# Order of the vector work, register loads and weight tiles in a 16-expert feed-forward stage

## The chip, the cores and the metric

The kernel runs on one core of one Trainium2 chip. The metric is the device time of one execution in microseconds (us); the median of three executions is given. The engines are PE (TensorE: matmuls; PEld is its weight load), DVE (VectorE), ACT (ScalarE), POOL (GpSimd) and SP (SyncE, which here only starts transfers). Each engine works through its own list of instructions in order and meets the others at semaphores.

## The reference, cut to what matters

A chain of blocks is applied to x (8 x 128 x 32 x 32): group norm and attention, a convolution block, a causal attention, a feed-forward block with 16 experts, a second attention with a scan, and a gated expert block. The change touches only the feed-forward block with 16 experts. For each of the 8192 tokens (rows of 128 values) the two experts with the highest router scores are used:

```python
router_logits = x @ router_w.T                       # 8192 x 16
top_vals, top_idx = jax.lax.top_k(router_logits, 2)
weights = jax.nn.softmax(top_vals, axis=-1)
combine = combine.at[jnp.arange(T)[:, None], top_idx].set(weights)
def step(acc, ew):                                   # over the 16 experts
    wg, wu, wd, ce = ew                              # 128x256, 128x256, 256x128
    hid = jax.nn.silu(x @ wg) * (x @ wu)
    y = hid @ wd
    return (acc + ce[:, None] * y, None)
```

## The kernel before, in words

The 16-expert block is three functions, one after another, with a barrier between them. `moe_route` normalises the tokens, picks two experts for each, and scatters each token's row (128 values, its number and its first expert) by indirect transfers on POOL's queue into `d_xs`, sorted by expert. It also loads the router and expert weights on SP's queue at its start (L1169 to L1170), for which PE waits (`m.loaded`, 48) before its loop over the 8 batches. At its end DVE works out a table for 144 tiles of 128 sorted rows: `m.row`, where a tile's rows begin, and `m.expert`, which weights it needs.

`moe_experts` goes through the 144 tiles (`TILES`). The work on tile n is: SP loads the rows into `xg` (a ring of 6 buffers); PE transposes them (`turn`, tile name `me_xTp`); DVE copies the result to SBUF (`copy_in`, `me_xT`); PE multiplies by the gate and up weights of the tile's expert (`gate_up_mm`, 512 columns, `me_gu`); ACT applies silu to the gate half (`silu_gate`, `me_silu`); DVE multiplies by the up half (`gated`, `me_hid`); PE transposes (`turn_hidden`, `me_hTp`); ACT copies (`copy_hidden`, `me_hT`); PE multiplies by the down weights (`down_mm`, `me_yp`); DVE copies the result out (`copy_out`, `me_y`) and works out the address of each row (`address`, `me_dest`); POOL scatters. Everything between `xg` and `y` has two buffers.

The order is written out by hand and is software-pipelined. In iteration n PE does `gate_up_mm(n)`, `turn(n + 1)`, `turn_hidden(n - 1)`, `down_mm(n - 2)`; DVE does `copy_in(n + 1)`, `gated(n)`, `address(n - 2)`, `copy_out(n - 2)`; ACT does `silu_gate(n)`, `copy_hidden(n - 1)`. The matmul `gate_up_mm(n)` waits for `x_out`, which `copy_in(n)` raises.

Two engines need numbers of the table in registers. SP loads 16 row positions at once, every 16 tiles (`GROUP`), and may start the load of tile n only once `turn(n - 6)` and `address(n - 6)` are done. PE loads one number for each tile (`place`, L1435), between `turn(n + 1)` and `turn_hidden(n - 1)`: the column at which the expert's weights begin in `m.w`, which holds gate, up and down weights of an expert side by side (768 values). Each register load is three kinds of instructions of the engine's sequencer: TENSOR_LOAD (one for all the numbers), then FUSED_REGOPS and SEQ_ASSERT for each number. At its end `moe_combine` reads the scattered results back.

Of the kernel before, what the change touches and what calls it, by code (L numbers as in the profile page):

```python
# [15 lines left out]
ALU = mybir.AluOpType  # L16
# [3 lines left out]
B, C, T = 8, 128, 1024  # L20
N = B * T
P = 128
# [104 lines left out]
class Semaphores:  # L127

    def __init__(self, nc, tag):  # L130
        self.nc, self.tag, self.taken = nc, tag, []
# [947 lines left out]
NE, FF = 16, 256  # L1079
RS = N + P  # L1080
TILES = 144
# [4 lines left out]
class Moe:  # L1086

    def __init__(self, nc, ctx, d_xs, d_ys):
        def sb(name, shape, dt=F32):  # L1090
            return ctx.enter_context(nc.sbuf_tensor("m_" + name, shape, dt))

        self.xs, self.ys = d_xs, d_ys
        self.w_router = sb("w_router", [P, NE])
        self.w = sb("w", [P, NE, 3 * FF])
        self.weight = sb("weight", [P, 2, B, NT])
        self.expert_f = sb("expert_f", [P, TILES])
        self.expert = sb("expert", [P, TILES], I32)
        self.row = sb("row", [P, TILES], I32)
        sem = Semaphores(nc, "m_")  # L1100
        ctx.callback(sem.give_back)
        self.loaded, self.scattered = sem("loaded"), sem("scattered")

def moe_route(nc, t, m, router, gate_up, down):

    with ExitStack() as ctx:
# [58 lines left out]
        with nc.Block() as block:  # L1166
            @block.sync
            def _(sp):
                for dst, src in ((m.w_router[:, :], router), (m.w[:, :, 0:2 * FF], gate_up), (m.w[:, :, 2 * FF:3 * FF], down)):  # L1169
                    sp.dma_start(dst, src).then_inc(m.loaded, 16)  # L1170

            @block.gpsimd
# [80 lines left out]
            def _(dve):  # L1253
# [97 lines left out]
                dve.tensor_tensor(begun[:, :, :], past[:, :, :], tiles[:, :].unsqueeze(1).to_broadcast([P, TILES, NE]),  # L1351
                                  ALU.mult).then_inc(table, 1)
                dve.wait_ge(table, 7)
                dve.tensor_scalar(m.expert[:, :], m.expert_f[:, :], float(NE - 1), float(3 * FF), ALU.min, ALU.mult)
                dve.scalar_tensor_tensor(iota_r[:, :], m.expert_f[:, :], float(RS), iota_r[:, :], ALU.mult, ALU.add)
                dve.tensor_reduce(first[:, :], begun[:, :, :], AX_X, ALU.add).then_inc(table, 1)
                dve.wait_ge(table, 8)
# [24 lines left out]
def moe_experts(nc, t, m):  # L1382

    with ExitStack() as ctx:
        def sb(name, shape, dt=F32):
            return ctx.enter_context(nc.sbuf_tensor("me_" + name, shape, dt))
# [4 lines left out]
        def psum(name, n):  # L1391
            return ctx.enter_context(nc.psum_tensor("me_" + name, [P, n], F32))

        XR, YR, GROUP = 6, 6, 16
        xg = [sb(f"xg{i}", [P, ROW]) for i in range(XR)]
        xT = [sb(f"xT{i}", [P, P]) for i in range(2)]
# [6 lines left out]
        gu_ps = [psum(f"gu{i}", HALF) for i in range(2)]  # L1403
# [8 lines left out]
        with nc.Block() as block:  # L1412
            @block.sync
            def _(sp):
                for n in range(TILES):
                    if n % GROUP == 0:
                        rows = nc.values_load_multi_w_load_instructions(
                            m.row[0:1, n:n + GROUP], engines=(mybir.EngineType.SP,), min_val=0, max_val=NE * RS)[1]
                    if n >= XR:
                        sp.wait_ge(turned, n - XR + 1)  # L1420
                        sp.wait_ge(dest_done, n - XR + 1)
                    sp.dma_start(xg[n % XR][:, :], m.xs[bass.ds(rows[n % GROUP], P), :]).then_inc(x_in[n % XR], 16)

            @block.tensor
            def _(pe):
                def turn(n):
                    pe.wait_ge(x_in[n % XR], 16 * (n // XR + 1))
                    if n >= 2:
                        pe.wait_ge(x_out, n - 1)
                    pe.transpose(xT_ps[n % 2][:, 0:P], xg[n % XR][:, 0:P], t.mat("ident")).then_inc(turned, 1)  # L1430

                weights = m.w[:, :, :].rearrange("p e f -> p (e f)")

                def place(n):
                    return nc.values_load_multi_w_load_instructions(  # L1435
                        m.expert[0:1, n:n + 1], engines=(mybir.EngineType.PE,), min_val=0, max_val=(NE - 1) * 3 * FF)[1][0]

                def gate_up_mm(n, at):
                    pe.wait_ge(x_out, n + 1)
                    if n >= 2:  # L1440
                        pe.wait_ge(hid_done, n - 1)
                    pe.matmul(gu_ps[n % 2][:, :], xT[n % 2][:, :], weights[:, bass.ds(at, 2 * FF)],
                              start=True, stop=True).then_inc(mm_g, 1)

                def turn_hidden(n):
                    pe.wait_ge(hid_done, n + 1)
                    if n >= 2:
                        pe.wait_ge(h_out, n - 1)
                    for f in range(2):
                        tr = pe.transpose(hT_ps[n % 2][:, f * P:(f + 1) * P], hid[n % 2][:, f * P:(f + 1) * P], t.mat("ident"))  # L1450
                    tr.then_inc(h_turned, 1)

                def down_mm(n, at):
                    pe.wait_ge(h_out, n + 1)
                    if n >= 2:
                        pe.wait_ge(y_out, n - 1)
                    for f in range(2):
                        mm = pe.matmul(y_ps[n % 2][:, 0:P], hT[n % 2][:, f * P:(f + 1) * P],
                                       weights[:, bass.ds(at + (2 * FF + f * P), P)], start=f == 0, stop=f == 1)
                    mm.then_inc(mm_d, 1)  # L1460

                turn(0)
                at = [place(0)]
                for n in range(TILES + 2):
                    if n < TILES:
                        gate_up_mm(n, at[n])
                    if n + 1 < TILES:
                        turn(n + 1)
                        at.append(place(n + 1))
                    if 1 <= n <= TILES:  # L1470
                        turn_hidden(n - 1)
                    if n >= 2:
                        down_mm(n - 2, at[n - 2])

            @block.vector
            def _(dve):
                def copy_in(n):
                    dve.wait_ge(turned, n + 1)
                    if n >= 2:
                        dve.wait_ge(mm_g, n - 1)  # L1480
                    dve.tensor_copy(xT[n % 2][:, :], xT_ps[n % 2][:, 0:P]).then_inc(x_out, 1)  # L1481

                def address(n):
                    dve.wait_ge(x_in[n % XR], 16 * (n // XR + 1))
                    if n >= YR:
                        dve.wait_ge(y_sent[n % YR], 16 * (n // YR))
                    x = xg[n % XR]
                    dve.scalar_tensor_tensor(dest[n % YR][:, :], x[:, P + 1:P + 2], m.expert_f[:, n:n + 1], x[:, P:P + 1],
                                             ALU.not_equal, ALU.add).then_inc(dest_done, 1)

                def gated(n):
                    dve.wait_ge(silu_done, n + 1)
                    if n >= 2:
                        dve.wait_ge(h_turned, n - 1)
                    dve.tensor_tensor(hid[n % 2][:, :], gu_ps[n % 2][:, FF:2 * FF], silu[n % 2][:, :], ALU.mult
                                      ).then_inc(hid_done, 1)

                def copy_out(n):
                    dve.wait_ge(mm_d, n + 1)
                    if n >= YR:  # L1500
                        dve.wait_ge(y_sent[n % YR], 16 * (n // YR))
                    dve.tensor_copy(y[n % YR][:, :], y_ps[n % 2][:, 0:P]).then_inc(y_out, 1)

                copy_in(0)
                for n in range(TILES + 2):
                    if n + 1 < TILES:
                        copy_in(n + 1)
                    if n < TILES:
                        gated(n)
                    if n >= 2:  # L1510
                        address(n - 2)
                        copy_out(n - 2)
# [1016 lines left out]
def layout(inputs):  # L2529
# [3 lines left out]
    w = i["L0_conv_qkv_w"].reshape(HEADS, 3, HD, C).transpose(1, 0, 2, 3).reshape(3, C, C)  # L2533
# [13 lines left out]
    gate_up = np.stack([i["L2_ffn_gate_w"], i["L2_ffn_up_w"]]).transpose(2, 1, 0, 3).reshape(C, -1)  # L2547
    down = i["L2_ffn_down_w"].reshape(NE, 2, P, C).transpose(2, 0, 1, 3).reshape(P, -1)
    w3 = np.concatenate([i["L3_attn_wq"], i["L3_attn_wk"], i["L3_attn_wv"]], 1)
    wo = np.zeros((P, 2, P), np.float32)  # L2550
    for h in range(HEADS):
# [2 lines left out]
            "ffn_gate": i["L3_ffn_gate_weight"].reshape(C, NEX),  # L2554
            "ffn_experts": np.ascontiguousarray(i["L3_ffn_experts"].transpose(1, 0, 2)),
            "router": np.ascontiguousarray(i["L2_ffn_router_w"].T),
            "gate_up": np.ascontiguousarray(gate_up.reshape(C, NE, 2 * FF)), "down": np.ascontiguousarray(down.reshape(P, NE, FF)),
            "vecs": np.ascontiguousarray(np.stack([vec[n] for n in VECS], 1)),
            "mats": np.ascontiguousarray(np.concatenate([mats[n] for n in MATS], 1))}

# [13 lines left out]
```

## Time and profile before

| | us |
|---|---|
| median of 3 executions | 4191.67 |
| lowest and highest | 4191.07, 4192.05 |
| profiled execution, its own time | 4191.07 |
| span of its trace | 4189.4 |
| routing stage (1439.6 to 1672) | about 233 |
| expert stage, from the first transfer (1678.2) to the last scatter's issue (1966.2) | about 288 |

Times inside the trace are counted from the start of its span. The stages were told apart by the lines of their first and last instructions. The share of busy time of an engine says nothing by itself; in the expert stage it matters which wait ends last ahead of each matmul.

### The profile page before, as it was taken

How to read it: one execution, taken by the hardware profiler on the slowest of the kernel's cores; microseconds unless marked ns; L12 is line 12 of the kernel's file. 1: busy time of each engine (PE TensorE's matmuls, PEld its weight loads, DVE VectorE, ACT ScalarE, POOL GpSimd, SP SyncE). 2: the span in 40 equal slices, each digit the busy share in tenths (PEclk: the TensorE clock that was granted, in tenths of full speed). 3: DMA queues.
4: the chain of work that ended last, by engine and by line, in shares of the span. 5: the costliest groups of instructions: out<-in, count | busy, mean ns of one | idle time of the engine just before them, and what ended most of it. 6: DMA issues, size and time to landing. Idle time of an engine off the chain costs nothing. (4 is left out here: it accounts for less than half of the span.)

```text
span 4189.4 us, 131358 instructions
## 1 busy us (share of the span) xinstructions
PE 3399.6 (81%) x54119; PEld 2118.1 (51%) x54119; DVE 3088.5 (74%) x7658; ACT 1871.6 (45%) x4392; POOL 1096.2 (26%) x1947
## 2 busy tenths in 40 slices
PE   5999999998769740897468999999778999998519
PEld 1222222222347540565337778877457788876414
DVE  7776777773866561455677999999778999997477
ACT  1555566666234300333336665555346655554200
POOL 1000110000000066454016543332145643332000
PEclk6999999999879855898559999999679999999559
DMA  6033222110000111223200000000000000000118
GB/s 139 1 53 52 52 53 50 39 21 10 0 1 1 61 47 46 60 68 96 86 6 10 9 9 9 9 9 6 4 8 10 14 9 9 9 4 8 46 62 301
DMA packets 102447, 155.93 MB, mean 37 GB/s; under 512 B 17060, under 2 KB 63017, under 8 KB 101824
## 3 DMA queue, kind: packets, MB, share of 16 engines
q1 hardware_dynamic: 87616, 120.28, 11.3%
q0 software_dynamic: 13088, 23.06, 1.9%
q8 instruction: 434, 7.11, 0.7%
q10 hardware_dynamic: 1152, 4.19, 0.2%
q14 instruction: 157, 1.29, 0.1%
HBM read 103.21 MB, written 45.30 MB: 35 GB/s over the span
## 5 line engine op out<-in xcount | busy, mean ns | idle before, releaser
L2057 ACT ACTIVATE s_E<-s_Y,s_M 128x9 f32<-128x9 f32 (+38 forms) x2048 | 656.7, 393 | 624.7 <-DVE s_M L1970 622.9
L343 DVE TENSOR_REDUCE half_max<-bm 128x1 f32<-128x512 f32 x1024 | 653.0, 685 | 226.5 <-PE bm L264 222.4
L1871 PE MATMUL g_x<-s_ik,s_iqm 128*32 128x1 f32 (+63 forms) x16384 | 673.2, 280 | 25.5 <-DVE g_o L1953 11.6
L455 ACT ACTIVATE E<-sc 128x1024 f32<-128x1024 f32 x512 | 521.3, 1025 | 356.6 <-PE sc L278 344.9
L1965 DVE SCALAR_TENSOR_TENSOR s_Y<-s_Y,g_x 128x9 f32<-128x9 f32 (+38 forms) x2048 | 576.2, 281 | 47.3 <-PE g_x L1871 1.2
L1883 PE MATMUL g_p<-mats,s_E 128*128 128x128 f32 x3072 | 449.2, 283 | 42.4 <-ACT s_E L2057 38.8
L264 PE MATMUL bm<-ks,qs 96*128 96x512 bf16 x1024 | 415.2, 408 | 75.4 <-DVE half_max L343 44.3
L1871 PEld LDWEIGHTS g_x<-s_ik,s_iqm 128*32 128x32 f32 x16384 | 392.1, 116 | 151.9 <-issue 74.7
L1883 PEld LDWEIGHTS g_p<-mats,s_E 128*128 128x128 f32 x3072 | 339.8, 144 | 108.9 <-ACT s_E L2057 64.9
L264 PEld LDWEIGHTS bm<-ks,qs 96*128 96x128 bf16 x1024 | 99.1, 97 | 549.8 <-DVE half_max L343 459.3
L1970 DVE TENSOR_REDUCE s_M<-s_Y 128x4 f32<-128x8 f32 (+56 forms) x512 | 350.7, 685 | 0.3
L278 PE MATMUL sc<-qs,ks 98*128 98x512 bf16 x1024 | 309.4, 385 | 1.2 <-ACT E L455 0.2
L1981 DVE TENSOR_TENSOR resid<-g_p,s_W 128x512 f32<-128x512 f32 x384 | 263.2, 685 | 60.0 <-PE g_p L1883 56.2
L1981 DVE TENSOR_TENSOR s_prob<-g_p,s_W 128x512 f32<-128x512 f32 x384 | 262.9, 685 | 39.7 <-PE g_p L1883 36.4
L292 PE MATMUL acc<-E,vx 128*32 128x512 f32 x2048 | 275.9, 611 | 0.3 <-ACT E L455 0.3
L1896 PE MATMUL g_o<-s_prob,s_iv 128*17 128x32 f32 x12288 | 245.8, 244 | 6.8 <-issue 6.8
L1896 PE MATMUL g_o<-resid,s_iv 128*17 128x32 f32 x12288 | 245.7, 244 | 1.5 <-issue 1.5
L1896 PEld LDWEIGHTS g_o<-s_prob,s_iv 128*17 128x17 f32 x12288 | 218.6, 115 | 20.1 <-issue 9.2
L1896 PEld LDWEIGHTS g_o<-resid,s_iv 128*17 128x17 f32 x12288 | 218.8, 115 | 12.7 <-issue 2.3
L2105 POOL TENSOR_TENSOR s_iqm<-xnp,s_head_mask 128x152 f32<-128x152 f32 x512 | 213.5, 448 | 29.4 <-PE g_x L1871 28.1
L2150 POOL TENSOR_TENSOR s_tmp<-s_tmp 128x256 f32<-128x256 f32 x128 | 94.1, 735 | 418.0 <-DVE s_tmp L2002 417.2
L1481 DVE COPY me_xT<-me_xTp 128x128 f32<-128x128 f32 x144 | 42.0, 292 | 208.3 <-PE me_xTp L1430 208.3
(353 smaller groups left out, 5238.2 us busy)
## 6 DMA issues: line engine op xcount, KB each, us to landing
e_spread<-d_gate SPq DMA_DIRECT2D x64, 512.0 KB
d_parts<-parts SPq DMA_DIRECT2D x8, 1536.0 KB, 5.9
qs<-d_parts SPq DMA_DIRECT2D x96, 128.0 KB, 8.2
ks<-d_parts SPq DMA_DIRECT2D x96, 128.0 KB, 12.2
me_xg<-d_xs SPq DMA_DIRECT2D x144, 65.0 KB, 1.9
mc_yb<-d_ys SPq DMA_DIRECT2D x8, 1024.0 KB, 5.7
resid<-in_x SPq DMA_DIRECT2D x8, 512.0 KB, 7.9
rden<-d_den POOLq DMA_DIRECT2D x16, 256.0 KB, 4.0
```

What stands on the lines that cost most here:

```text
L264: pe.matmul(bm[n % 2][:, :], qs[u % RING][0:KROWS, h, tile * P:(tile + 1) * P], ks[u % RING][0:KROWS, h, k * HALF:(k + 1) * HALF], start=T ...
L278: mm = pe.matmul(sc[n % 2][:, j * HALF:(j + 1) * HALF], ks[u % RING][:, h, s0:s0 + P], qs[u % RING][:, h, th * HALF:(th + 1) * HALF], star ...
L292: mm = pe.matmul(acc[32 * h:32 * h + 32, :], vx[b % 2][:, 2 * sp + j, HG * hg + h, :], E[:, G % 2, h, j * HALF:(j + 1) * HALF], start=(sp ...
L343: dve.tensor_reduce(half_max[n // SETS % 2][:, idx // 2, idx % 2:idx % 2 + 1], bm[n % 2][:, :], AX_X, ALU.max).then_inc(max_done, 1)
L455: act.activation(E[:, G % 2, h, :], sc[n % 2][:, :], ACT.Exp, scale=0.25).then_inc(exp_done, 1)
L1871: mm = pe.matmul(x_ps[u % 3][32 * b:32 * (b + 1), rho % 2, 0:n + 1], iqm[n // WINDOW % 2][:, b, x0:x0 + D, :], s.ik[:, b, rho, 0:n + 1], s ...
L1883: tr = pe.transpose(p_ps[i % 2][:, rho, :], E[:, m % 2, rho, jt * P:(jt + 1) * P], t.mat("ident"))
L1896: mm = pe.matmul(o_ps[g // NB][32 * h4:32 * h4 + HD + 1, g % NB, rho:ROWS:D, :], s.iv[:, rho, jt, hh, :], prob[c % 2][:, :, jt, rho, g // ...
L1965: dve.scalar_tensor_tensor(Y[:, at % (D * YR), 1:2 + n], Y[:, (at - 1) % (D * YR), c0:c0 + n + 1], 1 / TAU, x_ps[u % 3][:, rho % 2, 0:n + ...
L1970: dve.tensor_reduce(M[:, D - 1 + D * m:D - 1 + D * (m + 1)], Y[:, D * (m % YR):D * (m % YR + 1), 0:2 + m], AX_X, ALU.max, negate=True).the ...
L1981: dve.tensor_tensor(prob[c % 2][:, m % CHUNK, jt, :, :, :, :].rearrange("p r b i h -> p (r b i) h"), p_ps[i % 2][:, :, :].rearrange("p r ( ...
L2057: act.activation(E[:, m % 2, rho, 0:m + 1], Y[:, D * (m % YR) + rho, 1:2 + m], ACT.Exp, bias=M[:, D - 1 + D * m + rho:D + D * m + rho]).th ...
```

## The change

It makes three edits in the 16-expert block. The weight tile `m.w` is split into two tiles, `w_gu` (gate and up) and `w_down`, each loaded as whole rows. PE's register loads are taken in groups of 16 tiles at the head of an iteration (n = 0, 16, ..., 128) in place of one for each tile, and hold the expert's number, from which the column is worked out where it is used. On DVE `gated(n)` is placed ahead of `copy_in(n + 1)`.

```diff
-        self.w = sb("w", [P, NE, 3 * FF])
+        self.w_gu = sb("w_gu", [P, NE * 2 * FF])
+        self.w_down = sb("w_down", [P, NE * FF])
...
-                for dst, src in ((m.w_router[:, :], router), (m.w[:, :, 0:2 * FF], gate_up), (m.w[:, :, 2 * FF:3 * FF], down)):
+                for dst, src in ((m.w_router[:, :], router), (m.w_gu[:, :], gate_up), (m.w_down[:, :], down)):
...
-                dve.tensor_scalar(m.expert[:, :], m.expert_f[:, :], float(NE - 1), float(3 * FF), ALU.min, ALU.mult)
+                dve.tensor_scalar(m.expert[:, :], m.expert_f[:, :], float(NE - 1), None, ALU.min)
...
-                def place(n):
-                    return nc.values_load_multi_w_load_instructions(
-                        m.expert[0:1, n:n + 1], engines=(mybir.EngineType.PE,), min_val=0, max_val=(NE - 1) * 3 * FF)[1][0]
...
-                    pe.matmul(gu_ps[n % 2][:, :], xT[n % 2][:, :], weights[:, bass.ds(at, 2 * FF)],
+                    pe.matmul(gu_ps[n % 2][:, :], xT[n % 2][:, :], m.w_gu[:, bass.ds(expert * (2 * FF), 2 * FF)],
...
-                                       weights[:, bass.ds(at + (2 * FF + f * P), P)], start=f == 0, stop=f == 1)
+                                       m.w_down[:, bass.ds(expert * FF + f * P, P)], start=f == 0, stop=f == 1)
...
+                experts = []
                 turn(0)
-                at = [place(0)]
                 for n in range(TILES + 2):
+                    if n % GROUP == 0 and n < TILES:
+                        experts = experts[-2:] + list(nc.values_load_multi_w_load_instructions(
+                            m.expert[0:1, n:n + GROUP], engines=(mybir.EngineType.PE,), min_val=0, max_val=NE - 1)[1])
+                        head = n - len(experts) + GROUP
                     if n < TILES:
-                        gate_up_mm(n, at[n])
+                        gate_up_mm(n, experts[n - head])
                     if n + 1 < TILES:
                         turn(n + 1)
-                        at.append(place(n + 1))
                     if 1 <= n <= TILES:
                         turn_hidden(n - 1)
                     if n >= 2:
-                        down_mm(n - 2, at[n - 2])
+                        down_mm(n - 2, experts[n - 2 - head])
...
                 copy_in(0)
                 for n in range(TILES + 2):
+                    if n < TILES:
+                        gated(n)
                     if n + 1 < TILES:
                         copy_in(n + 1)
-                    if n < TILES:
-                        gated(n)
```

On the host the two weight arrays are laid out to match, with the same values in the same order.

## Rows read from the trace of the kernel before

**Rows 1.** The page: busy time of each engine; SP's load of a tile's rows (last column: us to landing).

```profile
PE 3399.6 (81%) x54119; PEld 2118.1 (51%) x54119; DVE 3088.5 (74%) x7658; ACT 1871.6 (45%) x4392; POOL 1096.2 (26%) x1947
...
me_xg<-d_xs SPq DMA_DIRECT2D x144, 65.0 KB, 1.9
```

**Rows 2.** Windows: length; busy PE, PEld, DVE, ACT, POOL; granted clock; DMA share; GB/s.

```profile
1678.00:1966.00 288.00, 262.62 (x1296) 174.25 (x1296) 150.82 (x576) 103.43 (x288) 140.52 (x143) 0.94 0.24 64
...
1800.00:1805.00 5.00, 5.00 (x28) 3.42 (x28) 3.05 (x13) 2.05 (x7) 2.89 (x3) 1.00 0.21 57
```

**Rows 3.** Timeline, one tile of the expert stage at full clock (start us, us).

```profile
1801.82 0.43 DVE L1495 TENSOR_TENSOR me_hid<-me_gu,me_silu 128x256 f32<-128x256 f32 x1
1801.93 0.30 PEld L1442 LDWEIGHTS me_gu<-m_w,me_xT 128*128 128x128 f32 x2
...
1802.16 0.21 DVE L1488 SCALAR_TENSOR_TENSOR me_dest<-me_xg,m_expert_f 128x1 uint32<-128x1 f32 x1
...
1802.90 0.27 PE L1430 MATMUL me_xTp<-mats,me_xg 128*128 128x128 f32 x1
...
1803.10 0.39 ACT L1520 ACTIVATE me_silu<-me_gu 128x256 f32<-128x256 f32 x1 [0.98 <-PE me_gu L1442]
...
1803.21 0.29 DVE L1481 COPY me_xT<-me_xTp 128x128 f32<-128x128 f32 x1 [0.63 <-PE me_xTp L1430]
...
1803.52 0.42 DVE L1495 TENSOR_TENSOR me_hid<-me_gu,me_silu 128x256 f32<-128x256 f32 x1
1803.63 0.30 PEld L1442 LDWEIGHTS me_gu<-m_w,me_xT 128*128 128x128 f32 x2
```

**Rows 4.** The gate-and-up matmul's instructions (ns min/median/max, first and last start us).

```profile
L1442 PE MATMUL me_gu<-m_w,me_xT x288: 592/595/1217, 1681.0 to 1961.0; 128*128 x144
```

**Rows 5.** Waits of the expert stage (total us, times, longest).

```profile
PE me_xTp L1430 <- DMA me_xg<-d_xs: 120.7, 9, 104.5
```

**Rows 6.** Timeline, gate-and-up matmuls after a break for a row load.

```profile
1810.70 1.91 PE L1442 MATMUL me_gu<-m_w,me_xT 128*128 x2
...
1813.51 1.02 PE L1442 MATMUL me_gu<-m_w,me_xT 128*128 x2
...
1815.14 1.09 PE L1442 MATMUL me_gu<-m_w,me_xT 128*128 x2
```

**Rows 7.** SP's register load of 16 numbers, and its next instructions (columns as in rows 4).

```profile
L1417 SPq TENSOR_LOAD <-m_row x1: 1010/1010/1010, 1801.3 to 1801.3; - x1
...
L1422 SPq FUSED_REGOPS  x2: 42/44/47, 1806.7 to 1807.3; - x2
```

**Rows 8.** Line 1435: PE's own register loads (columns as in rows 4).

```profile
L1435 PEldq TENSOR_LOAD <-m_expert x144: 295/301/496, 1680.0 to 1958.9; - x144
L1435 PEldq FUSED_REGOPS  x144: 151/151/165, 1680.6 to 1959.3; - x144
```

**Rows 9.** Timeline, a tile near the start of the expert stage, at low clock.

```profile
1686.48 0.50 PEld L1442 LDWEIGHTS me_gu<-m_w,me_xT 128*128 128x128 f32 x2 [0.43 <-issue]
...
1688.59 0.38 ACT L1520 ACTIVATE me_silu<-me_gu 128x256 f32<-128x256 f32 x1 [1.72 <-PE me_gu L1442]
```

**Rows 10.** A window elsewhere in the trace, PE partly busy (columns as in rows 2).

```profile
1185.00:1198.00 13.00, 6.13 (x51) 5.26 (x49) 12.79 (x73) 9.40 (x23) 0.00 (x0) 1.00 0.00 0
```

**Rows 11.** Windows: gate-and-up weights load, down weights load, x loads (last column GB/s).

```profile
1442.00:1452.00 10.00, 0.00 (x0) 0.00 (x0) 3.88 (x20) 0.30 (x1) 0.00 (x0) 0.62 1.03 383
1453.00:1458.00 5.00, 0.00 (x0) 0.00 (x0) 0.00 (x0) 0.00 (x0) 0.00 (x0) 0.50 1.09 350
6.00:12.00 6.00, 0.59 (x2) 0.50 (x2) 4.56 (x8) 0.00 (x0) 0.00 (x0) 1.00 1.02 416
```

**Rows 12.** Waits of the routing stage.

```profile
PE mr_tin L1210 <- DMA m_w<-in_down: 18.9, 1, 18.9
```

**Rows 13.** POOL's scatters of the routing stage, and the commonest reason for its idle time.

```profile
L1192 POOL DMA_INDIRECT d_xs<-mr_xt,mr_pos x128: 964/971/2492, 1476.4 to 1642.1; - x128
...
  issue: 38.7, 127
```

More of the change, by code:

```diff
@@ L1430, in turn, with gate_up_mm @@
                     pe.transpose(xT_ps[n % 2][:, 0:P], xg[n % XR][:, 0:P], t.mat("ident")).then_inc(turned, 1)
-                weights = m.w[:, :, :].rearrange("p e f -> p (e f)")
-                def place(n):
-                    return nc.values_load_multi_w_load_instructions(
-                        m.expert[0:1, n:n + 1], engines=(mybir.EngineType.PE,), min_val=0, max_val=(NE - 1) * 3 * FF)[1][0]
-                def gate_up_mm(n, at):
+                def gate_up_mm(n, expert):
                     pe.wait_ge(x_out, n + 1)
@@ L1451, in turn_hidden, with down_mm @@
                     tr.then_inc(h_turned, 1)
-                def down_mm(n, at):
+                def down_mm(n, expert):
                     pe.wait_ge(h_out, n + 1)
@@ L2556, in layout @@
             "router": np.ascontiguousarray(i["L2_ffn_router_w"].T),
-            "gate_up": np.ascontiguousarray(gate_up.reshape(C, NE, 2 * FF)), "down": np.ascontiguousarray(down.reshape(P, NE, FF)),
+            "gate_up": np.ascontiguousarray(gate_up), "down": np.ascontiguousarray(down),
             "vecs": np.ascontiguousarray(np.stack([vec[n] for n in VECS], 1)),
```

## The prediction, made before the changed kernel ran

> **What bounds the kernel now.** I first read the page [rows 1]: PE is busy for 81% of the span, but that is an average over stages. So I cut the span at the stages that the diff touches, with the view of windows [rows 2]. In the expert stage PE is busy for 262.6 of 288 us, and in the 5 us from 1800 for all of them, at full clock: PE sets the pace there.
>
> Then the timeline of one tile [rows 3]. From one weight load of gate-and-up to the next pass 1.70 us. Two things stand there that matter for the change. First, `copy_in` of the next tile (DVE L1481) starts at 1803.21, before silu of the present tile (ACT L1520, 1803.10 to 1803.49) has ended: DVE uses the time of silu for that copy, and takes up `gated` (L1495) at 1803.52, 0.03 us after silu. Second, the copy ends at 1803.50 and the weight load of the next gate-and-up follows at 1803.63, 0.13 us later. PE's matmuls follow one another without a hole up to there, so the copy arrives just in time: it is already the last arrival, with no slack, and whatever delays it delays every tile.
>
> The stage from the first gate-and-up (1681.0) to the last (1961.0 is its second half, so 1960.5) [rows 4] is 279.5 us for 143 intervals; at 1.70 they would be 243. The other 37 us are about 4 at the start, at low clock, and about 32 at the eight places where SP reloads its registers: PE waits 120.7 - 104.5 = 16 us for rows there [rows 5], and after each break the clock is low for a tile or two (an interval of 2.81, 1810.70 to 1813.51, ahead of one of 1.63) [rows 6].
>
> **Edit 1, DVE's order.** With `gated(n)` ahead of `copy_in(n + 1)`, the copy that `gate_up_mm(n + 1)` waits for stands behind `gated(n)`, which waits for silu(n), which waits for `gate_up_mm(n)`. That closes a loop through three engines, and one turn of it is one tile. From [rows 3]: weight load of gate-and-up to the start of silu, 1801.93 to 1803.10, 1.17; silu 0.39; silu to `gated` 0.03; `gated` to the start of DVE's next instruction, 1801.82 to 1802.16, 0.34; copy 0.29; copy to the next weight load 0.13. The sum is 2.35 us against 1.70. PE's other work in a tile (0.7 us from 1802.90 on) ends long before, and lies in the shadow. Bounds: if the copy starts only when `gated` has ended in full (0.42), 2.43; if some steps are shorter with a partly idle PE, 2.30. I take 2.35: 143 x 0.65 = +93.
>
> At low clock silu starts 2.11 us after the weight load (1686.48 to 1688.59) [rows 9], so the same loop gives 2.11 + 0.39 + 0.03 + 0.34 + 0.29 + 0.13 = 3.29; PE's own work, which fills 1.70 at full clock, fills twice that, so a tile takes 3.4 there.
>
> Does the clock hold, with PE idle some 0.6 us in each 2.35? It would be busy for about 75%. Elsewhere it was busy for 6.1 of 13 us at full clock throughout [rows 10], so I take full clock.
>
> **Edit 2, PE's register loads.** What goes: 144 times a TENSOR_LOAD of 0.30 and a FUSED_REGOPS of 0.15 [rows 8], with what lies between about 0.6 us of the sequencer. They lie under the 0.97 us between gate-and-up's weight load and `turn` (1801.93 to 1802.90) [rows 3], in which PE streams: gain nothing. With the old order on DVE it would be at most 1.70 - 1.63 = 0.07 for each tile, 1.63 being 1813.51 to 1815.14 [rows 6]; with the loop above, nothing.
>
> What comes: nine loads of 16 numbers at the head of an iteration, in front of `gate_up_mm(n)`, with nothing on PE to hide them but what it has in its pipe. The nearest row is SP's load of 16: TENSOR_LOAD at 1801.3, next instruction at 1806.7 [rows 7], 5.4 us. PE's sequencer may need a little more for each number; sixteen whole loads of 0.6 would be 9.6, the upper bound; a TENSOR_LOAD of 16 alone, 1.0 [rows 7], is the lower. I take 5.4, as it is the same load on another engine's sequencer.
>
> At the start: PE's first own load begins at 1680.0, when the first rows have come, beside the copy [rows 8]; now the load of 16 begins there and the first gate-and-up waits for its end: 1680.0 + 5.4 + 0.1 = 1685.5 in place of 1681.0, +4.5. Three to four tiles at low clock until the clock rises cost 3.5 x 1.05 = 3.7, like the 4 of before.
>
> At each of eight later heads: PE's sequencer passes `turn(n)` only when its rows have landed, and SP reloads just then for the same tile. The load of a tile's rows is allowed after `address` of six tiles before; with tiles of 2.35 the rows have three of them, 7.05, plus the 0.97 until PE wants them: 8.0, against 0.6 for the issue of the load before (1806.7 to 1807.3), 5.4 for the reload [rows 7] and 1.9 for landing [rows 1], 7.9. So SP's reload hardly stops PE's matmuls any more, and the 32 us of before go, but the sequencer is held at that `turn` until about 0.85 us after its gate-and-up. I estimate 0.6 more for `turn_hidden` and `down_mm`, whose matmuls take about that, then 5.4 for the load and 0.1 to the weight load: 6.95 in place of 2.35, +4.6. PE is idle for over 4 us meanwhile, so the clock will fall as after the breaks of before; one to two tiles at 3.4 in place of 2.35 add 1.3. Together 5.9 x 8 = +47. Bounds: 3.6 with rows that land early and the clock held; 8 if the rows are late as well.
>
 The DVE instruction that loses its multiplication stays one instruction: 0.
>
> **Edit 3, weights as whole rows.** The load of 4.2 MB gate-and-up ran at 383 GB/s (pieces of 512 values, 2 KB), the 2.1 MB of down at 350 (256 values, 1 KB); x, in rows of 4 KB, came at 416 [rows 11]. At 416 the 6.3 MB take 15.1 us in place of 4.2 / 0.383 + 2.1 / 0.350 = 17.0. PE waits 18.9 us for exactly this [rows 12], POOL waits for PE's results, and from its first scatter at 1476.4 POOL waits for nothing but its own issue, 127 times [rows 13]. So the gain goes straight through. Between 0 (no faster) and 3.5, I take 2.4, as the longest pieces may run better still. The Trainium skill (DMA: Bandwidth & Descriptors, Specifications) says that transfers of at least 512 B run at line rate; by it the pieces were long enough already and the gain would be 0, the sum 2.4 higher. The trace disagrees so far: 350 GB/s at 1 KB against 416 at 4 KB.
>
> **The sum**, against the profiled execution's own 4191.1 (span 4189.4 and 1.7 around it; 0.6 below the median of 4191.7): first gate-and-up 1685.5; 143 x 2.35 = 336.0; low clock at the start 3.7; eight heads 47.2; last gate-and-up at 2072.4 in place of 1960.5, +111.9. What follows it is the same chain as before (the last hidden tile waits for silu and `gated` either way). With -2.4 for the weights: +109.5, so 4300.6, rounded to 4300.
>
> **Rivals.**
> - *The clock does not hold.* Every tile then takes 3.4: 143 x 1.05 = +150, less the 14 already counted as low, 4436. For it: the idle spell in each tile and nine breaks of over 4 us. Against it: [rows 10]. The Trainium skill (TensorE: Matmul & The Clock Gate, A second HAM failure mode) tells of frequent short idle spells of PE that make the clock swing between its levels; by that rule part or all of this would come. Chance 0.04.
> - *The new order costs nothing,* because the copy is not the last arrival or silu ends early enough. Then only the reloads stay: +4.5, eight times about 4.6 on top of SP's breaks, which remain (37), less 5 for shorter intervals and 2.4: 4225. For it: PE is never seen idle inside a tile [rows 2]. Against it: 1803.10 and 1803.21 in [rows 3]. Chance 0.03.
> - *Faster: PE's sequencer sets the pace.* If the single loads are what holds a tile at 1.70, their removal lets it fall to 1.63 at least: 143 x 0.07 = 10, and 2.4 for the weights, 4179. It decides in favour only if a load of 16 costs less than 12 / 9 = 1.4 us, hidden in SP's break. For it: 1.63 exists [rows 6]. Against it: the TENSOR_LOAD of 16 alone is 1.0 [rows 7]. Chance 0.02.
> - *The change does not do what it says:* the loads are spread or folded so that the break at the heads is small (1 to 2 us). The loop stays: 4300 - 8 x 3.9 - 4 = 4265. Chance 0.05, just below my range.
>
> **The numbers.** My forecast, loop and reloads both, has 0.86. Its own spread: intervals of 2.30 to 2.43 (-7 to +12), heads of 3.6 to 8 (-18 to +17), the register arithmetic (0 to +6), weights (-1 to +2), which do not all fall on one side: 4272 to 4332. The other cases hold little, so the range is this one, a little wider: 4268 to 4335. A measurement of this kernel tells about 0.2% (8 us) from no change. Faster by more than that 0.02, within it 0.01, slower 0.97.
>
> **What would show it.** In the changed profile: gate-and-up matmuls 2.35 us apart; DVE's copy directly behind `gated`, which is released by silu; PE waiting for DVE's `me_xT` in nearly every tile, about 0.5 us or more each; on PE's queue nine TENSOR_LOADs of 1 us; no long wait for `me_xg`; a granted clock near 0.9 in the stage; the first scatter of routing at 1474. The prediction is wrong if the interval stays under 2 us, if the clock of the stage is near 0.5, or if PE's load of 16 takes another time than SP's.

## The result, and the profile after

The changed kernel takes 4300.76 us (median of 4 executions, 4285.73 to 4311.10), the one before 4191.37 beside it (4 executions, 4177.19 to 4192.05): a ratio of 1.0267, 95% interval 1.0243 to 1.0291. The forecast was 4300, slower. Single executions of the changed kernel lie up to 25 us apart, so what follows is read from the traces by stage, and only the sum from the times.

The page after, the line of PE:

```profile
PE 3438.5 (80%) x54119; PEld 2128.0 (49%) x54119; DVE 3076.0 (71%) x7658; ACT 1871.6 (43%) x4392; POOL 1093.0 (25%) x1947
```

It looks like the line of before [rows 1], although 114 us have been added. The windows (columns as in [rows 2]) show them in the expert stage:

```profile
1678.00:2080.00 402.00, 296.88 (x1296) 183.30 (x1296) 138.33 (x576) 103.29 (x288) 139.91 (x143) 0.92 0.16 46
```

PE counts 297 us of 402, where it had 263 of 288 [rows 2]. The timeline of one tile, against [rows 3]:

```profile
1800.49 0.39 ACT L1518 ACTIVATE me_silu<-me_gu 128x256 f32<-128x256 f32 x1 [1.63 <-PE me_gu L1437]
...
1800.91 0.42 DVE L1493 TENSOR_TENSOR me_hid<-me_gu,me_silu 128x256 f32<-128x256 f32 x1 [1.39 <-ACT me_silu L1518]
1801.25 0.28 DVE L1479 COPY me_xT<-me_xTp 128x128 f32<-128x128 f32 x1
...
1801.67 0.30 PEld L1437 LDWEIGHTS me_gu<-m_w_gu,me_xT 128*128 128x128 f32 x2 [0.63 <-issue]
1801.68 1.12 PE L1437 MATMUL me_gu<-m_w_gu,me_xT 128*128 x2 [0.44 <-DVE me_xT L1479]
...
1802.83 0.38 ACT L1518 ACTIVATE me_silu<-me_gu 128x256 f32<-128x256 f32 x1 [1.63 <-PE me_gu L1437]
```

The loop can be read round: silu at 1800.49, `gated` 0.42 later, the copy 0.34 after that, the weight load 0.42 after the copy starts, silu again 1.16 later: 2.34 us. `gated` is released by silu and PE by the copy. Before, the copy ran during silu.

The waits of the stage (total us, times, longest), against [rows 5]:

```profile
DVE me_hid L1493 <- ACT me_silu L1518: 257.8, 144, 7.8
...
PEld me_xTp L1431 <- DMA me_xg<-d_xs: 108.8, 9, 104.7
PE me_xTp L1431 <- DMA me_xg<-d_xs: 104.4, 1, 104.4
...
PE me_gu L1437 <- DVE me_xT L1479: 54.7, 122, 1.0
```

PE's matmuls wait for rows once, at the start; the breaks at SP's reloads are gone (16 us before). PE's weight loads still wait 4.1 us for rows at eight places, which is the sequencer held at `turn`. For the copy PE waits 122 times, 0.45 us each; in the kernel before, the waits for it come to 0.9 us in all:

```profile
PE me_gu L1442 <- DVE me_xT L1481: 0.9, 2, 0.5
```

In place of SP's breaks stand PE's own. A head is an iteration at which a block of registers is loaded. The timeline around one head, gate-and-up matmuls only:

```profile
1722.79 1.12 PE L1437 MATMUL me_gu<-m_w_gu,me_xT 128*128 x2 [0.44 <-DVE me_xT L1479]
...
1729.95 2.07 PE L1437 MATMUL me_gu<-m_w_gu,me_xT 128*128 x2 [5.26 <-issue]
...
1733.31 2.00 PE L1437 MATMUL me_gu<-m_w_gu,me_xT 128*128 x2
...
1736.52 1.12 PE L1437 MATMUL me_gu<-m_w_gu,me_xT 128*128 x2
```

and what PE's queue did meanwhile (columns as in [rows 4]):

```profile
L1461 PEldq FUSED_REGOPS  x16: 146/146/151, 1725.2 to 1729.5; - x16
L1461 PEldq SEQ_ASSERT  x16: 18/18/18, 1725.4 to 1729.7; - x16
L1461 PEldq TENSOR_LOAD <-m_expert x1: 1122/1122/1122, 1724.0 to 1724.0; - x1
```

From 1724.0 to 1729.7 the sequencer fetches the 16 numbers (1.12 us) and unpacks them, 0.29 us apiece, and the matmuls stand for 5.26 us. The interval is 7.16 us, and the next two are 3.36 and 3.21, since the clock has fallen from full (2.4 GHz) to half (1.2 GHz; the granted clock is 0.50 from 1730 to 1735): gate-and-up shows 2.07 in place of 1.12.

Routing, against [rows 11 to 13], the columns as there: the load of the two weight tiles, PE's wait for it, POOL's scatters.

```profile
1443.00:1453.00 10.00, 0.00 (x0) 0.00 (x0) 4.58 (x23) 0.30 (x1) 0.13 (x1) 0.64 0.94 398
1454.00:1458.00 4.00, 0.00 (x0) 0.00 (x0) 0.00 (x0) 0.00 (x0) 0.00 (x0) 0.50 0.94 401
```

```profile
PE mr_tin L1211 <- DMA m_w_down<-in_down: 16.5, 1, 16.5
```

```profile
L1193 POOL DMA_INDIRECT d_xs<-mr_xt,mr_pos x128: 963/967/2502, 1475.5 to 1640.7; - x128
```

The stage's first matmul starts at 1441.3 here and at 1439.6 before, so the first scatter comes 34.2 us into the stage in place of 36.8: 2.6 less. The first load of a tile's rows, at 1676.8 in place of 1678.2, comes 3.1 us earlier in the same count.

### The profile page after: what moved, and what is told of

The parts are those of the page before. It is cut to its first block and busy times, and to the rows that moved or that the text cites. A ratio compares the mean times of both kernels' runs of the same rounds, so it can differ in the third digit from the quotient of the medians.

```text
span 4303.2 us, 131223 instructions
## 1 busy us (share of the span) xinstructions
PE 3438.5 (80%) x54119; PEld 2128.0 (49%) x54119; DVE 3076.0 (71%) x7658; ACT 1871.6 (43%) x4392; POOL 1093.0 (25%) x1947
## 5 line engine op out<-in xcount | busy, mean ns | idle before, releaser
L1437 PE MATMUL me_gu<-m_w_gu,me_xT 128*128 x288 | 177.3, 700 | 102.7 <-DVE me_xT L1479 54.7
L1493 DVE TENSOR_TENSOR me_hid<-me_gu,me_silu 128x256 f32<-128x256 f32 x144 | 61.1, 424 | 257.8 <-ACT me_silu L1518 257.8
```

## The experiments

Every version was run beside the kernel before on the same chip, whose median was 4181 to 4186 us in those sessions; ratios are to those. The three versions with an extra instruction were executed once each, so they are read by their traces alone. The stage measure is the start of the first to the start of the last gate-and-up matmul instruction, which is 280.0 us before (1681.0 to 1961.0 [rows 4]; 0.5 of it belongs to the last matmul's second half) and 390.8 after (1684.7 to 2075.5). Two later versions that keep SP's breaks and the intervals of 1.70 have 276.1 and 276.2. The 4 us lie mostly in how many tiles run at low clock at the start and behind the breaks, so stages with SP's breaks can be compared only to that.

### The order undone, the loads of 16 kept

```diff
                 for n in range(TILES + 2):
-                    if n < TILES:
-                        gated(n)
                     if n + 1 < TILES:
                         copy_in(n + 1)
+                    if n < TILES:
+                        gated(n)
```

> The changed kernel with copy_in(n + 1) ahead of gated(n) again; whole-row weights and PE's loads of 16 stay. Theory A (the order on DVE closes a loop of 2.34 us through PE, ACT and DVE): intervals fall to 1.63 to 1.70, which gives back 143 x 0.66 = 94 us, but SP's breaks come back in front of PE's loads, about 9 us at each of eight heads in place of 6.7: 4301 - 94 + 18 = 4225, between 4210 and 4240. Theory B (PE's loads of 16 numbers are what costs, the order is hidden): intervals stay near 2.34 or the time stays above 4280.

```profile
L1437 PE MATMUL me_gu<-m_w_gu,me_xT x288: 592/660/1218, 1684.5 to 2011.9; 128*128 x144
```

```profile
PE me_xTp L1431 <- DMA me_xg<-d_xs: 121.0, 9, 104.4
```

327.4 us, intervals of 1.70, ratio 1.0157 (1.0132 to 1.0181), 4246.78. Theory A holds in kind: the order's undoing gives back 63 us of the stage, and SP's breaks are there again (121.0 as before). My 4225 was too low, and the time lies above the 4240 that I had allowed: I had given back 94 and put 9 us on each head. It was 143 x 0.64 = 91.5 and 10.1 us a head against 6.6, which is 28 more: 63.5. SP's break and PE's load stand one after the other, as one head shows:

```profile
1715.84 0.33 PE L1431 MATMUL me_xTp<-mats,me_xg 128*128 128x128 f32 x1 [1.94 <-DMA me_xg<-d_xs]
...
1722.38 2.07 PE L1437 MATMUL me_gu<-m_w_gu,me_xT 128*128 x2 [5.41 <-issue]
```

The intervals of 1.70 also answer the rival by which PE's single loads set the pace: here they are gone, and the tile has not become shorter.

### Only the order

```diff
-                    if n + 1 < TILES:
-                        copy_in(n + 1)
                     if n < TILES:
                         gated(n)
+                    if n + 1 < TILES:
+                        copy_in(n + 1)
```

> The kernel before with only gated(n) ahead of copy_in(n + 1). Theory A: intervals of 2.34 us, +143 x 0.64 = 92, less nearly all of the 32 us at SP's reloads, since rows now have three tiles of 2.34 us to land: 4191 + 92 - 30 = 4253, between 4243 and 4270, and no wait of PE for rows after the first. Theory B: 4191 to 4200, intervals of 1.70.

```profile
L1442 PE MATMUL me_gu<-m_w,me_xT x288: 592/606/1218, 1664.1 to 2002.6; 128*128 x144
```

```profile
PE me_xTp L1430 <- DMA me_xg<-d_xs: 104.2, 1, 104.2
```

338.5 us, intervals of 2.33, ratio 1.0143 (1.0124 to 1.0163), which is +60; +62 was expected. PE waits for rows once, and at three of SP's eight reloads the interval is 2.5. So the order alone adds 143 x 0.64 = 91 us and hides SP's eight breaks. The two parts add up almost: 338.5 - 280.0 = 58.5 for the order, 327.4 - 280.0 = 47.4 for the loads, 105.9 together against 110.8 for both, a difference hardly above the 4 us that such stages vary by.

### Only the weights

```diff
-        self.w = sb("w", [P, NE, 3 * FF])
+        self.w_gu = sb("w_gu", [P, NE * 2 * FF])
+        self.w_down = sb("w_down", [P, NE * FF])
...
-                    pe.matmul(gu_ps[n % 2][:, :], xT[n % 2][:, :], weights[:, bass.ds(at, 2 * FF)],
+                    pe.matmul(gu_ps[n % 2][:, :], xT[n % 2][:, :], m.w_gu[:, bass.ds(at * (2 * FF), 2 * FF)],
```

> The kernel before with only the weight tile split and loaded as whole rows; PE still loads one number per tile, and multiplies it where it is used. Theory A (longer pieces move faster and the gain goes straight through POOL's chain): PE waits 16.5 us for the weights in place of 18.9, 4189. Rival (pieces of 1 and 2 KB were at line rate): 18.9 and 4191. If the multiplication costs an instruction inside the tile, intervals rise from 1.70 to about 1.74 and the time by 6; I expect 1.70.

```profile
PE mr_tin L1211 <- DMA m_w_down<-in_down: 16.5, 1, 16.5
```

The wait is 16.5 us, and the first scatter comes 34.2 us into the stage; the intervals are 1.70, so the multiplication costs nothing that shows. In the whole time it cannot be seen: ratio 0.9997 (0.9980 to 1.0015, ten executions). The trace shows the gain of 2.6 in the stage; that it reaches the end was not shown by a time. This run does not part the length of the pieces from the split of the tile, which come together.

### SP's numbers one at a time

```diff
-                    if n % GROUP == 0:
+                    if n % 1 == 0:
                         rows = nc.values_load_multi_w_load_instructions(
-                            m.row[0:1, n:n + GROUP], engines=(mybir.EngineType.SP,), min_val=0, max_val=NE * RS)[1]
+                            m.row[0:1, n:n + 1], engines=(mybir.EngineType.SP,), min_val=0, max_val=NE * RS)[1]
```

> The kernel before with SP loading one row number per tile in place of 16 at once. Theory A (the 32 us above 1.70 per tile are SP's reloads of 5.4 us plus the low clock behind them): SP needs about 0.6 for the load and 0.6 for the issue, under the 1.70 of a tile, so the breaks go: 4191 - 32 = 4159, between 4153 and 4170, clock at full throughout the stage after its start. Rival (the breaks are the clock's or the transfers' own): within 5 us of 4191.

```profile
L1442 PE MATMUL me_gu<-m_w,me_xT x288: 592/595/1217, 1685.2 to 1933.0; 128*128 x144
```

247.8 us, 32.2 less than before (28 less than the 276 of the other two), as the 32 us that the prediction had put on SP's reloads; ratio 0.9903 (0.9886 to 0.9921), which is 33 to 48 us. The median, 4143.48, lies under the 4153 that I had as the lowest, in part because the kernel before took 4181 here and not 4191, in part by a gain that I had not counted. SP's first block of 16 stands in front of the first row load of all:

```profile
L1422 SPq DMA_DIRECT2D me_xg<-d_xs x144: 337/338/398, 1682.3 to 1928.0; - x144
```

From routing's first matmul (1448.8) that is 233.5 us, where it was 238.6 before (1439.6 to 1678.2): 5 us more, so 37 in all. The same load of registers that costs 5.4 us in a block of 16 shows no cost when it comes in sixteen pieces, each under a tile's own work. That is what the changed kernel gave up on PE.

### One more DVE instruction, at three places

```diff
                     if n < TILES:
                         gated(n)
+                    dve.memset(idle[n % 4][:, :], 0.0)
                     if n + 1 < TILES:
                         copy_in(n + 1)
```

> The changed kernel with one more DVE instruction (a memset of 256 columns of a tile that nobody reads, 0.2 to 0.27 us) between gated(n) and copy_in(n + 1). Theory A (these two stand in the loop that sets the tile's time): every interval grows by the whole of it, from 2.34 to 2.54 to 2.61; first to last gate-and-up 390 + 29 to 38 us. Rival (DVE has room: it is idle over a third of the tile): intervals stay 2.34.

```profile
L1438 PE MATMUL me_gu<-m_w_gu,me_xT x288: 592/692/1217, 1667.8 to 2082.1; 128*128 x144
```

In the changed kernel the memset lasts 0.27 us and every interval goes from 2.34 to 2.56; the stage has 414.3 in place of 390.8. That is less than the 419 that I had as the lowest, since the intervals at the heads are shorter in slower tiles (6.6 to 6.9 us in place of 7.0 to 7.8).

The same instruction in the kernel before, behind the copy:

```diff
                     if n + 1 < TILES:
                         copy_in(n + 1)
+                    dve.memset(idle[n % 4][:, :], 0.0)
                     if n < TILES:
                         gated(n)
```

> The kernel before with the same extra instruction between copy_in(n + 1) and gated(n). Theory A (the copy is the last arrival; gated is wanted only a tile later, with some 0.5 us to spare): intervals stay 1.70, first to last 279.5 give or take 3. Rival (any DVE work counts, or gated is in the chain too): 1.9 and above.

```profile
L1443 PE MATMUL me_gu<-m_w,me_xT x288: 592/595/1217, 1675.9 to 1952.1; 128*128 x144
```

276.2 us, intervals of 1.70, as with no extra instruction: free. And ahead of the copy, behind its wait:

```diff
                     dve.wait_ge(turned, n + 1)
+                    dve.memset(idle[n % 4][:, :], 0.0)
                     if n >= 2:
                         dve.wait_ge(mm_g, n - 1)
```

> The kernel before with the same extra instruction ahead of the copy in copy_in(n + 1), behind its wait for the transpose, so that it cannot run in DVE's idle time. Theory A (the copy has no slack even in the kernel before): intervals of 1.90 to 1.97, first to last 279.5 + 29 to 38, less about 5 since SP's reloads find slower tiles: 303 to 312. Rival (PE's pipe covers a late copy, as the waits of only 0.9 us suggest): 280 to 285.

```profile
L1443 PE MATMUL me_gu<-m_w,me_xT x288: 592/692/1217, 1671.1 to 1977.0; 128*128 x144
```

305.9 us, intervals of 1.91, 0.21 us more. The timeline of that run:

```profile
1801.74 0.27 DVE L1480 MEMSET me_idle<- 128x256 f32 x1 [0.84 <-PE me_xTp L1431]
1801.93 0.23 DVE L1483 COPY me_xT<-me_xTp 128x128 f32<-128x128 f32 x1
...
1802.29 0.30 PEld L1443 LDWEIGHTS me_gu<-m_w,me_xT 128*128 128x128 f32 x2 [0.17 <-issue]
```

The copy starts 0.19 us behind the start of the memset, and the tile is longer by about that. DVE waits 0.84 us for PE just ahead of it, and still no time is to be had: one and the same instruction is free at one place and costs 0.21 us in each tile at the next. This was the claim on which the prediction rested, that the copy is the last arrival already in the kernel before, and it is shown.

### PE's numbers in groups of 4

```diff
-                    if n % GROUP == 0 and n < TILES:
+                    if n % 4 == 0 and n < TILES:
                         experts = experts[-2:] + list(nc.values_load_multi_w_load_instructions(
-                            m.expert[0:1, n:n + GROUP], engines=(mybir.EngineType.PE,), min_val=0, max_val=NE - 1)[1])
-                        head = n - len(experts) + GROUP
+                            m.expert[0:1, n:n + 4], engines=(mybir.EngineType.PE,), min_val=0, max_val=NE - 1)[1])
+                        head = n - len(experts) + 4
```

> The changed kernel with PE's register loads in groups of 4 at 36 heads in place of groups of 16 at nine. A load of 4 should take about 0.46 + 0.06 + 4 x 0.29 = 1.7 us, where PE's sequencer is free for about 1.5 us in each tile of 2.34. Theory A (a load costs only what sticks out of the idle time that the loop leaves, and the clock falls only behind a long break): about 0.2 us at each head and no low clock after the start, first to last gate-and-up 338 + 7 = 345 in place of 390. Rival (each load costs its whole length, whatever its size): 36 x 1.7 = 61 on top of 335, 396 or more.

```profile
L1437 PE MATMUL me_gu<-m_w_gu,me_xT x288: 592/692/1218, 1682.8 to 2028.9; 128*128 x144
```

```profile
L1461 PEldq TENSOR_LOAD <-m_expert x36: 327/331/519, 1681.0 to 2019.6; - x36
```

```profile
1700.00:2025.00 325.00, 257.74 (x1221) 160.15 (x1222) 128.56 (x543) 96.51 (x271) 132.97 (x136) 1.00 0.20 54
```

346.1 us (345 expected), and full clock for the 325 us from 1700 on, with intervals of 2.34 and most heads at 2.4 to 2.5 (2.7 to 3.3 at the eight that meet a reload of SP). So 45 of the 52 us that the loads of 16 added to the order's (390.8 - 338.5) come from their being one block, longer than the loop's idle time. Ratio 1.0138 (1.0106 to 1.0171).

### A version that beats both

Whole-row weights, SP's and PE's numbers one at a time, DVE's order as before; once with `turn(n + 1)` where it was, and twice ahead of `gate_up_mm(n)`:

```diff
                 for n in range(TILES + 2):
+                    if n + 1 < TILES:
+                        turn(n + 1)
                     if n < TILES:
                         gate_up_mm(n, at[n])
                     if n + 1 < TILES:
-                        turn(n + 1)
                         at.append(place(n + 1))
```

> The kernel before, DVE's order and PE's single loads kept, with whole-row weights, SP loading one row number per tile, and turn(n + 1) ahead of gate_up_mm(n) on PE, so that the copy of the next tile runs under the 0.9 us of gate-and-up. Theory A (after SP's breaks, the late copy is what stands between 1.70 and PE's own 1.63): intervals of 1.63, 10 us less than e4 in the expert stage (247.3 to about 237), and 2.6 for the weights: about 0.987 of the kernel before, near 4137 if that one takes 4191. Rival (1.70 is PE's own time, or the early transpose now waits for rows): 0.990 or above.

> The kernel before with SP loading one row number per tile and with whole-row weights, turn(n + 1) where it was. Expected from the single changes: intervals of 1.70, first to last gate-and-up 247, first scatter 34.1 us after the stage's first matmul in place of 36.8: 42 us less in the two stages than the trace of before, 0.990 of its time. If the early turn was worth what the intervals say, it stands 3 to 10 us above its sister run of the same chip; if not, the same.

> The kernel of e7 once more, on the same chip and with the same runs of the kernel before as e9. Expected: 0.988 to 0.990, 3 to 10 us below e9; first to last gate-and-up 244. A difference of less than 3 us between them would leave the early turn's worth open, since single executions of every version spread over 20 us.

With the turn where it was:

```profile
L1441 PE MATMUL me_gu<-m_w_gu,me_xT x288: 592/595/1217, 1665.5 to 1913.7; 128*128 x144
```

```profile
PE me_xTp L1431 <- DMA me_xg<-d_xs: 99.5, 1, 99.5
```

With the early turn, second run:

```profile
L1441 PE MATMUL me_gu<-m_w_gu,me_xT x288: 592/595/1062, 1681.8 to 1927.6; 128*128 x144
```

```profile
PE me_xTp L1431 <- DMA me_xg<-d_xs: 106.0, 11, 99.4
```

The times are 4147.51 (ratio 0.9916, 0.9886 to 0.9945) without the early turn, and 4148.01 (0.9907, 0.9880 to 0.9934) and 4148.91 (0.9907, 0.9877 to 0.9936) with it. All beat the kernel before by some 0.9%, and none is told apart from SP's single loads alone. Without the early turn the two stages are 39 us shorter than before (31.8 and 7.5), where 42 were expected. The early turn does bring the intervals from 1.70 to 1.63, but of the 10 us that this should give only 2.4 remain in the second run (248.2 against 245.8) and 3.4 in the first (244.8): PE now wants a tile's rows sooner and waits for them ten times, 106.0 - 99.4 = 6.6 us, where it waited only at the start. In the times nothing of it is seen. My expectations of 0.987, and of 3 to 10 us between the two, were wrong.

## Why the prediction was right

The mechanism was the one forecast: a loop closed by DVE's order, and blocks of register loads on PE. Several sizes were off. Its points in its own order, with what the traces gave:

- *The loop on DVE.* Forecast 2.35 us and +93; measured 2.34, and 91 in the run with the order alone. The price of each link came from rows of before, and the changed trace has the same links.
- *The copy has no slack before.* Shown by the two places of the extra instruction, against a wait total of 0.9 us.
- *The clock holds in the loop.* Full clock for 325 us with PE busy 79% of the time, in the run with loads of 4. The rule of the Trainium skill (TensorE: Matmul & The Clock Gate, A second HAM failure mode) on frequent short idle spells did not come to bear here: with a spell in every tile the clock did not fall in those 325 us. It fell behind longer breaks, the one of 5.26 us above and, in the kernel before, one of 2.24 us ahead of the slow matmul at 1810.70 [rows 6]:

```profile
1808.70 0.33 PE L1430 MATMUL me_xTp<-mats,me_xg 128*128 128x128 f32 x1 [2.24 <-DMA me_xg<-d_xs]
```

- *PE's loads of 16.* First gate-and-up: forecast 4.5 us later for the load, 2.4 sooner for the weights. From the stage's first matmul it is 243.4 us after (1441.3 to 1684.7) and 241.4 before (1439.6 to 1681.0), so +2.0, as forecast to 0.1. That is luck in part: SP's first row load came 3.1 us sooner, so the load of registers cost 5.1; both are more than forecast, and the two cancel. The heads were mis-sized a little: 5.9 us forecast, 6.6 measured (390.4 from first to last matmul, less 143 x 2.34, less 3 at the start, by 8). Of that, the interval at the head is 7.28 us on average where 6.95 was forecast. The load took 5.8 from its TENSOR_LOAD to the next instruction and not 5.4, so PE's load of 16 does take another time than SP's, which the prediction had named as a sign of being wrong; the difference was small enough to leave the sum in its range. The low clock behind a head cost 1.7 us, not 1.3. A tile at low clock took 3.29, the sum that the prediction had for the loop, and not the 3.4 that it took from twice PE's work; it was low for one tile or two, mostly two.
- *SP's breaks vanish.* Forecast for tiles of 2.35, by 8.0 us of lead against 7.9; seen in the changed kernel and in the order alone. The margin was as thin as worked out: intervals of 2.5 at three of SP's eight reloads in the latter.
- *Weights.* Forecast 2.4, measured 2.6 at the first scatter. The size is luck in part. The rates that the prediction used give 1.9 us, and it took 2.4 because longer pieces might run better than 416 GB/s. The pieces of 32 and 16 KB (a row of each tile) ran at 398 to 401, not at the 416 of x in 4 KB rows; by these rates the gain is 1.2. Yet the load landed 2.3 us earlier, counted from the stage's first matmul; what the other 1.1 is was not found. By the Trainium skill (DMA: Bandwidth & Descriptors, Specifications) transfers of 512 B are long enough for line rate; the traces disagree, with 350 GB/s at 1 KB and 383 at 2 KB against 398 to 416 for longer pieces.

The sum: +110.8 in the expert stage, +2.0 ahead of it inside routing, and +1.0 behind it (from the last gate-and-up instruction to the first of `moe_combine` on ACT, 1961.0 to 1977.9 before and 2075.5 to 2093.4 after: 16.9 and 17.9). With 1.7 us that the changed kernel's trace was already behind when routing began, and 1.7 less after the combine, it is the 113.8 between the spans 4189.4 and 4303.2. The forecast was 109.5. It was 5.6 short for the heads and 1.0 for what comes behind the stage, and too high by 1.4 for the loop and by 0.7 for the start. That the median met the forecast to 1 us is partly luck, as the executions spread over 25 us; the interval of the ratio is 102 to 122 us.

Of the rivals, the clock's fall (4436), the order for nothing (4225), the faster one (4179) and the loads without a break (4265) are each contradicted by a number above, in this order: clock 0.92; intervals of 2.34, with PE waiting for the copy 122 times; intervals of 1.70 without the single loads; and 5.26 us at a head.

## What to carry to other kernels

Before two instructions of an engine change places, walk the loop that the new order closes: if the second one feeds the matmul from which the first one's input comes, the whole chain becomes the tile's time if it is longer than the work of the busiest engine, however idle each engine is (2.34 us here against 1.70). The slack of an instruction is read from when its consumer starts against when it could, not from waits: here a wait total of 0.9 us hid the last arrival, and DVE waited 0.84 us ahead of the one copy that could not be late. Register loads belong in small pieces under work that covers them; in one block of 16 they cost their length here, and then the clock. On the engine that starts the transfers, such a block also delays the first of them, by 5 us in this kernel.

## What was not expected

Executions of one kernel differ by up to 25 us, and the traces show where: the first attention's last `acc` matmul starts at 1030.8 in the kernel before, 1015.4 in the run with the order alone and 1041.1 in that with SP's single loads, with the same code up to there. From the first matmul of routing on, the parts that were not changed agree within some 6 us. What makes the first attention vary was not examined and stays open; it is why an edit of 2.6 us shows in a trace and not in a median.

A TENSOR_LOAD takes 0.30 us for one number, 0.33 for four and 1.10 for 16 on PE. The longer part of a block of 16 is what follows it: 16 times 0.29 us on PE.
